# Causal attention in a fused block: scores from bf16 stacks of six products instead of f32r stacks of three, with the weighing last in a unit and another order at the stage's opening

### Which function is being tuned?

```python
h = _rmsnorm(x, ln1_w)
q = (h @ wq.T)...   # NH = 4 heads of HD = 16
k = (h @ wk.T)...   # NKV = 2 heads of HD = 16, each used by two query heads
v = (h @ wv.T)...
q = q * cos + _rotate_half(q) * sin
k = k * cos + _rotate_half(k) * sin
scores = jnp.einsum('bhtd,bhsd->bhts', q, k) / jnp.sqrt(jnp.float32(HD))
scores = jnp.where(causal[None, None], scores, jnp.float32(-1e+30))
att = jax.nn.softmax(scores, axis=-1)
y = jnp.einsum('bhts,bhsd->bhtd', att, v)...
x = x + y @ wo.T
```

### Which lines change?

The stacks become bf16: q and k are each split in three bf16 parts, and six products of parts (`Q_PARTS`, `K_PARTS`, which stood in the file before) take 96 rows; three more rows carry the shift. Each key head has its own 99-row tile. The stacks are made by `stack`, a chain of small operations on GpSimd (on VectorE for the first chunk and the first block). `weigh` moves behind the unit's last score, and the raw scores are interleaved singly. The shift is turned from a tile of its own. The fills of `QS` and `QT` go, `VA` is filled in two parts, the second behind the split of the weights. In the plan the first stack and the third split come earlier.

```diff
--- before.py
+++ after.py
@@ -797,10 +797,24 @@
 
 LEAD = 3
 BLOCKS = [(0, qb) for qb in range(CHUNKS)] + [(1, qb) for qb in reversed(range(CHUNKS))]
-PARTS = 3
-ROWS = PARTS * HD
-SHIFTS = 2
-HALF = 64
+
+
+def stack(eng, chain, src, out, rest, parts):
+
+    def block_of(i):
+        return out[:, :, :, i * HD:(i + 1) * HD]
+
+    first = [parts.index(k) for k in range(3)]
+    for k in range(3):
+        chain.ready()
+        chain.then(eng.tensor_copy(block_of(first[k]), rest if k else src))
+        chain.ready()
+        if k < 2:
+            chain.then(eng.tensor_tensor(rest, rest if k else src, block_of(first[k]), ALU.subtract))
+        for i, part in enumerate(parts):
+            if part == k and i != first[k]:
+                chain.then(eng.tensor_copy(block_of(i), block_of(first[k])))
+    chain.ready()
 
 
 def units_of(n):
@@ -860,9 +874,9 @@
     raw = [(n, u) for n in range(last) for u in range(len(units_of(n)))]
     jobs = causal_jobs()
     ahead = before_block(1)
-    plan = [(None, [], [("split", 0), ("split", 1), ("rows", 0), ("project", 0), ("rope", 0), ("rows", 1),
-                        ("project", 1), ("stack", 0), ("keys", 0), ("query", 0, 0), ("query", 0, 1)]),
-            (None, raw[:ahead], [("rope", 1), ("split", 2), ("keys", 1), ("stack", 1), ("rows", 2),
+    plan = [(None, [], [("split", 0), ("split", 1), ("rows", 0), ("project", 0), ("rope", 0), ("stack", 0), ("rows", 1),
+                        ("project", 1), ("split", 2), ("keys", 0), ("query", 0, 0), ("query", 0, 1)]),
+            (None, raw[:ahead], [("rope", 1), ("keys", 1), ("stack", 1), ("rows", 2),
                                  ("query", 1, 0), ("query", 1, 1), ("project", 2)]),
             (None, raw[ahead:ahead + 2], [("rope", 2), ("shift", 0, 0), ("shift", 0, 1), ("keys", 2), ("stack", 2),
                                           ("split", 3)])]
@@ -892,6 +906,7 @@
              for i, job in enumerate(TURNS)]
     LASTN = len(BLOCKS) - 1
     ALL = before_block(LASTN + 1)
+    FIRST = 2
 
     with ExitStack() as ctx:
         m = Scope(nc, ctx, "ca")
@@ -908,10 +923,14 @@
         direct = m.sb("direct", [P, CT, NH + NKV, HD])
         turned = m.sb("turned", [P, CT, NH + NKV, HD])
         QK = m.sb("QK", [P, TILES, NH + NKV, HD])
-        KS = m.sb("KS", [P, 2, CT, NKV, HALF])
-        QS = m.sb("QS", [P, 3, CT, 2, NKV, HALF])
-        KT = m.sb("KT", [P, BATCH, SEQ], F32R)
-        QT = m.sb("QT", [P, 3, NH, CH], F32R)
+        KS = m.sb("KS", [P, 2, CT, NKV, STACK + SHIFT + 1], BF16)
+        QS = m.sb("QS", [P, 3, CT, NH, STACK], BF16)
+        k_rest = m.sb("k_rest", [P, 2, CT, NKV, HD])
+        q_rest = m.sb("q_rest", [P, 2, CT, NH, HD])
+        shift = m.sb("shift", [P, CT, NH, SHIFT + 1], BF16)
+        left = m.sb("left", [P, CT, NH])
+        KT = m.sb("KT", [STACK + SHIFT, BATCH, NKV, SEQ], BF16)
+        QT = m.sb("QT", [STACK + SHIFT, 3, NH, CH], BF16)
         VA = m.sb("VA", [P, TILES, NKV, VW])
         probs = m.sb("probs", [P, 2, NH, CH])
         peaks = m.sb("peaks", [P, CT, NH, CHUNKS])
...
@@ -958,6 +974,8 @@
         squares_made = m.sem("squares_made")
         sums_made = m.sem("sums_made")
         dve_chain = m.sem("dve_chain")
+        pool_chain = m.sem("pool_chain")
+        turned_bf16 = pX[:].bitcast(BF16)
         block = ctx.enter_context(nc.Block())
 
         def wait_taken(eng, i):
@@ -974,6 +992,38 @@
         def tiles_of(n):
             b, qb = BLOCKS[n]
             return slice(b * BT + qb * CT, b * BT + (qb + 1) * CT)
+
+        def rope(eng, chain, p):
+            b, c, tiles = chunk_of(p)
+            own = slice(c * CT, (c + 1) * CT)
+            half = HD // 2
+            wait_taken(eng, TURN["project", p])
+            if p:
+                eng.wait_ge(roped, p)
+            eng.tensor_tensor(direct[:], qk[:, p % 2, :, :, :], bcast(cos[:, own, :], 2, NH + NKV),
+                              ALU.mult).then_inc(products_made, 1)
+            for lo, hi in ((0, half), (half, 0)):
+                eng.tensor_tensor(turned[:, :, :, lo:lo + half], qk[:, p % 2, :, :, hi:hi + half],
+                                  bcast(sin[:, own, lo:lo + half], 2, NH + NKV), ALU.mult).then_inc(products_made, 1)
+            eng.wait_ge(products_made, 3 * p + 3)
+            eng.tensor_tensor(QK[:, tiles, :, :], direct[:], turned[:], ALU.add).then_inc(roped, 1)
+            eng.wait_ge(roped, p + 1)
+            if p:
+                eng.wait_ge(ks_made, p)
+            if p >= 2:
+                wait_ready(eng, ("keys", p - 2))
+            stack(eng, chain, QK[:, tiles, NH:NH + NKV, :], KS[:, p % 2, :, :, :], k_rest[:, p % 2, :, :, :], K_PARTS)
+            eng.sem_inc(ks_made, 1)
+
+        def stack_queries(eng, chain, n):
+            b, qb = BLOCKS[n]
+            eng.wait_ge(roped, chunk_order(b, qb) + 1)
+            if n:
+                eng.wait_ge(qs_made, n)
+            if n >= 3:
+                wait_ready(eng, ("query", n - 3, 1))
+            stack(eng, chain, QK[:, tiles_of(n), 0:NH, :], QS[:, n % 3, :, :, :], q_rest[:, n % 2, :, :, :], Q_PARTS)
+            eng.sem_inc(qs_made, 1)
 
         @block.tensor
         def _(pe):
@@ -1003,20 +1053,30 @@
             def turn_keys(p):
                 turn_free(("keys", p))
                 pe.wait_ge(ks_made, p + 1)
-                for t in range(CT):
-                    last = pe.transpose(pX[:, t * P:(t + 1) * P], KS[:, p % 2, t, :, :].rearrange("p k e -> p (k e)"),
-                                        ident[:])
+                for kv in range(NKV):
+                    for t in range(CT):
+                        col = (kv * CT + t) * P
+                        last = pe.transpose(turned_bf16[0:STACK + SHIFT, col:col + P],
+                                            KS[:, p % 2, t, kv, 0:STACK + SHIFT], identb[:])
                 last.then_inc(turn_ready, 1)
 
-            def turn_queries(kind, n, i):
-                turn_free((kind, n, i))
-                if kind == "query":
-                    pe.wait_ge(qs_made, n + 1)
-                else:
-                    pe.wait_ge(shift_made, n + 1)
-                for t in range(CT):
-                    last = pe.transpose(pX[:, t * P:(t + 1) * P], QS[:, n % 3, t, i, :, :].rearrange("p k e -> p (k e)"),
-                                        ident[:])
+            def turn_queries(n, half):
+                turn_free(("query", n, half))
+                pe.wait_ge(qs_made, n + 1)
+                for h in range(2):
+                    for t in range(CT):
+                        col = (h * CT + t) * P
+                        last = pe.transpose(turned_bf16[0:STACK, col:col + P], QS[:, n % 3, t, 2 * half + h, :], identb[:])
+                last.then_inc(turn_ready, 1)
+
+            def turn_shift(n, half):
+                turn_free(("shift", n, half))
+                pe.wait_ge(shift_made, n + 1)
+                for h in range(2):
+                    for t in range(CT):
+                        col = (h * CT + t) * P
+                        last = pe.transpose(turned_bf16[STACK:STACK + SHIFT, col:col + P],
+                                            shift[:, t, 2 * half + h, 0:SHIFT], identb[:])
                 last.then_inc(turn_ready, 1)
 
             def turn_output(n):
@@ -1053,27 +1113,27 @@
                     wait_taken(pe, TURN["keys", chunk_order(b, c)])
                 if r and h % 2 == 0:
                     pe.wait_ge(raw_free, 2 * r + h // 2 - 1)
-                last = pe.matmul(pM[:, h, 0:keys], QT[:, n % 3, h, t * P:(t + 1) * P],
-                                 KT[:, b, c * CH:c * CH + keys], start=True, stop=not diag)
+                last = pe.matmul(pM[:, h, 0:keys], QT[0:STACK, n % 3, h, t * P:(t + 1) * P],
+                                 KT[0:STACK, b, h // 2, c * CH:c * CH + keys], start=True, stop=not diag)
                 if diag:
                     last = pe.matmul(pM[:, h, t * P:keys], identb[:], masks[:, 1, :], start=False, stop=True)
                 if h % 2:
                     last.then_inc(raw_ready, 1)
 
-            def scores(n, u, hh):
+            def scores(n, u, h):
 
                 e = before_block(n) + u
                 b, qb = BLOCKS[n]
                 c, t = units_of(n)[u]
                 q0 = t * P if c == qb else 0
-                if u == 0 and hh == 0:
+                if u == 0 and h == 0:
                     wait_taken(pe, TURN["shift", n, 1])
-                if 4 * e + hh >= 2:
-                    pe.wait_ge(probs_made, 4 * e + hh - 1)
-                last = pe.matmul(pS[:, hh % 2, q0:CH], KT[:, b, (c * CT + t) * P:(c * CT + t + 1) * P],
-                                 QT[:, n % 3, hh, q0:CH], start=True, stop=c != qb)
+                if 4 * e + h >= 2:
+                    pe.wait_ge(probs_made, 4 * e + h - 1)
+                last = pe.matmul(pS[:, h % 2, q0:CH], KT[:, b, h // 2, (c * CT + t) * P:(c * CT + t + 1) * P],
```

(151 more changed lines are left out.)

### What did one profiled run look like?

One profiled execution on the slowest core, in us unless ns is written; L12 is line 12 of the kernel. 1 busy time (PEld: TensorE's weight loads), 2 busy tenths in 40 slices (PEclk: granted clock), 3 DMA queues, 4 the chain that ended last, 5 costly groups with the idle time before them and its releaser, 6 DMA issues. The chain is left out here.

```text
span 2473.6 us, 34983 instructions
## 1 busy us (share of the span) xinstructions
PE 2181.2 (88%) x10820; PEld 1415.9 (57%) x10820; DVE 1572.4 (64%) x1902; ACT 1470.7 (59%) x2195; POOL 629.2 (25%) x804
## 2 busy tenths in 40 slices
PE   5489999969999983799999999999999997559998
PEld 2368888857888862455555544444444444535555
DVE  4667777766777764567776767666555543836555
ACT  4367777747777761456666667677777764124333
POOL 3213324251324232222212200000000000236666
PEclk9589999969999995899999999999999997579999
DMA  3000000000000000000000000000000001078976
GB/s 79 0 1 0 0 0 0 0 0 0 0 0 0 0 0 10 1 1 1 1 1 1 1 1 1 1 1 1 1 1 1 1 1 33 0 151 162 172 166 113
DMA packets 41704, 55.85 MB, mean 23 GB/s; under 512 B 16768, under 2 KB 18176, under 8 KB 41600
## 3 DMA queue, kind: packets, MB, share of 16 engines
q1 hardware_dynamic: 40880, 54.35, 10.8%
q10 hardware_dynamic: 720, 0.13, 0.0%
HBM read 52.10 MB, written 2.36 MB: 22 GB/s over the span
## 5 line engine op out<-in xcount | busy, mean ns | idle before, releaser
L1303 DVE TENSOR_REDUCE ca.peaks<-ca.pM 128x2 f32<-128x1024 f32 (+3 forms) x576 | 643.7, 1135 | 389.7 <-PE ca.pM L1056 234.3
L1168 ACT ACTIVATE ca.probs<-ca.pS 128x512 f32<-128x512 f32 (+3 forms) x1152 | 627.6, 563 | 321.1 <-PE ca.pS L1073 212.1
L1073 PE MATMUL ca.pS<-ca.QT,ca.KT 128*128 128x512 f32 (+3 forms) x1152 | 499.5, 442 | 36.3 <-ACT ca.QT L1159 19.3
L1073 PEld LDWEIGHTS ca.pS<-ca.QT,ca.KT 128*128 128x128 f32 x1152 | 218.1, 191 | 355.4 <-ACT ca.probs L1168 313.8
L1056 PE MATMUL ca.pM<-ca.KT,ca.QT 128*128 128x512 f32 (+3 forms) x1152 | 379.1, 407 | 19.5 <-DVE ca.peaks L1303 17.1
L573 ACT ACTIVATE ga.attn<-ga.pS 128x1024 f32<-128x1024 f32 x256 | 263.6, 1030 | 156.1 <-PE ga.pS L498 139.2
L722 DVE TENSOR_TENSOR ga.attn_lo<-ga.attn,ga.attn_hi 128x1024 fp32r<-128x1024 f32 x256 | 313.9, 1226 | 35.5
L1092 PE MATMUL ca.pO<-ca.probs,ca.VA 128*32 128x512 f32 (+3 forms) x2304 | 289.5, 575 | 0.1
L575 ACT ACTIVATE ga.attn<-ga.attn 128x1024 f32<-128x1024 f32 x256 | 271.6, 1061 | 30.1
L718 DVE CAST ga.attn_hi<-ga.attn 128x1024 fp32r<-128x1024 f32 x256 | 179.9, 703 | 164.8 <-ACT ga.attn L575 164.7
L1056 PEld LDWEIGHTS ca.pM<-ca.KT,ca.QT 128*128 128x128 f32 x1152 | 217.9, 197 | 51.5 <-DVE ca.peaks L1303 25.4
(11 more groups left out here) (228 smaller groups left out, 2983.9 us busy)
## 6 DMA issues: line engine op xcount, KB each, us to landing
ex.wb<-wd SPq DMA_DIRECT2D x96, 160.0 KB
ex.wb<-wd SPq DMA_DIRECT2D x48, 256.0 KB
ex.wb<-wd SPq DMA_DIRECT2D x32, 224.0 KB
ex.wb<-wd SPq DMA_DIRECT2D x80, 64.0 KB
tok.x<-x SPq DMA_DIRECT2D x16, 256.0 KB, 8.5
out<-all.H SPq DMA_DIRECT2D x16, 128.0 KB, 5.5
ro.raw<-w SPq DMA_DIRECT2D x4, 340.0 KB, 5.4
ex.wb<-wd SPq DMA_DIRECT2D x32, 28.0 KB
```

The source lines that it names most:

```text
L1073: last = pe.matmul(pS[:, hh % 2, q0:CH], KT[:, b, (c * CT + t) * P:(c * CT + t + 1) * P], QT[:, n % 3, hh, q0:CH], start=True, stop=c != qb)
L1168: act.activation(probs[:, e % 2, hh, q0:CH], pS[:, hh % 2, q0:CH], ACT.Exp, scale=float(HD) ** -0.5).then_inc(probs_made, 1)
L1303: dve.tensor_reduce(peaks[:, t, 2 * k:2 * k + 2, c:c + 1].rearrange("p h c -> p (h c)"), pM[:, 2 * k:2 * k + 2, 0:keys], AX.X, ALU.max).th ...
```

### What were the times without the change?

| what | value |
|---|---|
| time, median of 3 | 2479.02 us |
| profiled execution: time, span | 2475.42 us, 2473.6 us |
| PE busy | 2181.2 us, 88% |
| DVE busy | 1572.4 us, 64% |
| ACT busy | 1470.7 us, 59% |
| POOL busy | 629.2 us, 25% |
| exponentials, L1168 | x1152, 563 ns each, 627.6 us |
| row maxima, L1303 | x576, 1135 ns each, 643.7 us |
| weighing, L1092 | x2304, 289.5 us |

### Faster or slower?

The edit saved 2.5% of the run time.

The kernel after takes 2418.68 us (median of 4 runs, 2412.29 to 2427.67) against 2480.72 us before: 0.9754 of the time, 95% interval 0.9716 to 0.9792. The profiled execution took 2415.14 us with a span of 2413.3 us.

What follows compares the result with a forecast made beforehand. The prediction took a ScalarE-TensorE loop, not either engine's throughput, as the bound: 2479 - 55 (loop) - 12 (opening) + 5 (evictions, stacks) = 2417 us, lowered to 2412 for ScalarE running on; 8 in 10 between 2375 and 2450.

Steps and rivals of the forecast that it cites:

- the loop: Stage's repeating unit: score, two exponentials, score, weighing between ScalarE and TensorE; 3.12 us forecast against 3.3.
- The term per plain unit: Score loop: the f32r weight load of 0.19 us, exposed twice, about halves; about 0.2 us off each unit.
- The number of units that gain: Attention stage: about 0.2 us saved in each of 288 units, 55 us in all.
- units with extra raw scores gain less: Stage units with extra raw scores: they lean on VectorE and gain less; no size given.
- the new order the same loop: TensorE's order in a unit: weighing goes last, but the loop stays score, two exponentials, score, weighing.
- The allowance of 5 us: ScalarE in the stage: later weighing may let it run on a little more, taking 2417 us to 2412.
- the prediction's term for the fills ahead of the split of the weights: Opening: query-tile and V fills leave the path before the weight split; 12 us less, if the weights have landed.
- booked that work on VectorE as a gain: Opening: first stack on VectorE offsets 5 of the 10 us given back to key evictions and GpSimd operations.
- Late stacks, the way to the other side: Key and query turns: late GpSimd stacks stall TensorE some 5 us in each of 28; 2490 us; slower 0.06.
- the 0.5 us of the prediction: Key evictions on ScalarE become twice as wide, costing 16 times some 0.5 us.

### Why the time fell, and by less than it could

**The main cause is the bf16 stacks, by way of a loop of latencies.** With the bf16 stacks and the opening of the change but TensorE's order of before, the kernel took 2398.37 us, 0.9689 of the kernel before on its chip (0.9673 to 0.9706). With the new order alone on f32r stacks it took 2492.4 us, 1.0072 (1.0055 to 1.0089). The whole change measured 0.9754 (0.9716 to 0.9792), 2418.68 us. So the stacks, with the opening, bring more than the whole gain and the order gives part of it back. In the traces of the kernel with the order of before, the stage behind its first exponential is 68.1 us shorter than before and the opening 6.5 us; so the stacks bring most. The forecast for the whole change was 2412 us, with 8 in 10 between 2375 and 2450.

**The prediction named the loop, and the loop was right.** It said that neither engine's throughput binds a unit of 3.3 us, but a chain: from a score product over two exponentials to the product that gets the freed bank, then the weighing, then the next score. In the traces after the change a plain unit (one that also makes the raw scores of one later unit and has no turn) took 2.95 us round this chain, with ScalarE busy for 2.16 of it. The products themselves kept their pace (0.22 us from start to start, about 0.23 before); a score's weight load fell from 191 to 98 ns. The Trainium skill, "TensorE: Matmul & The Clock Gate", section "LDWEIGHTS (loading the stationary operand)", gives a load of P columns about P/1.2 ns, an estimate of 107 ns for 128 columns; the trace agrees for bf16, and the f32r load took twice as long as a 16-bit one.

**The term per plain unit was too small.** The prediction took 0.2 us off each unit; 0.36 us went. The weight loads and the score's latency account for 0.20 of it: 0.54 to 0.49 us from score to exponential, and 0.21 to 0.06 us from the moment that a bank is free to the score's product (0.16 forecast). The other 0.16 us were not in the sum, which kept 1.24 us for the two exponentials in the loop; they took 1.08, 0.54 apiece instead of 0.62. Before the change, two raw products stood between the first score and the second, which started late (each of these rows holds two products):

```profile
1604.69 0.62 PE L1056 MATMUL ca.pM<-ca.KT,ca.QT 128*128 128x512 f32 x2
...
1605.15 0.89 PE L1073 MATMUL ca.pS<-ca.QT,ca.KT 128*128 128x512 f32 x2
```

The first exponential had started at 1604.89 and ended at 1605.49, and the second score, 0.40 us long, was ready only at 1605.55. After the change the second score is in its bank before the first exponential ends (1480.80 against 1481.06). That this part belongs to the interleaving is shown twice: with f32r stacks and the new order a plain unit fell from 3.31 to 3.16 us (four exponentials in 2.28 us, 2.48 before), and with bf16 stacks and the weighing last, raw scores in pairs gave 3.11 us where single ones gave 2.94.

**The number of units that gain was too large.** The prediction spread the 0.2 us over all 288 units, for 55 us, and the stage did lose 54.7 us. But 40.6 us of that come from 121 plain units (0.34 us each on average). The units with key, query and output turns went from 3.66 to 4.15, 4.23 to 4.20 and 3.55 to 4.16 us and lost 13.3 us together; units with shift turns gained 8.8 and all others 18.6. The prediction also held that units with extra raw scores gain less: the six with two raw units and no turn went from 4.72 to 3.85 us, the largest gain of all. The total matched because the errors cancelled; that was luck, and the match doesn't confirm the split.

**What took it back is the weighing last, and the prediction called the new order the same loop.** In a plain unit that is so. A turn is a set of transposes on TensorE whose result another engine copies out of the accumulation banks. In a unit with a query turn, the transposes stand behind the weighing, reach ScalarE when it has been idle for 0.97 us, and its copy of 1.02 us holds up the next unit. With the turns and the extra raw scores put ahead of the weighing and nothing else moved, the same copy ran under the weighing, a query unit measured in both went from 4.06 to 3.39 us, and the kernel took 2381.92 us, 0.9638 of the kernel before (0.9615 to 0.9662). That is 1.2% of the time below the change as made, with plain units unchanged at 2.94 us. The allowance of 5 us that the prediction made for a ScalarE that runs on under the late weighing had the wrong sign over the kernel as a whole.

**The output units are mostly a matter of the clock.** VectorE takes their turn, so that the account above doesn't cover them. At the full granted clock they rose by 0.2 us (3.22 to 3.28 us before, 3.43 to 3.44 after), an estimate of 3 of their 8.5 us over 14 units; the rest comes from five units that a stretch at half the clock touches after the change, three before. With bf16 stacks and the order of before they took 3.05 us at the full clock, with the turns ahead of the weighing 3.38 to 3.40. Why they lose the 0.2 us was not tried.

**The weighing's neighbours matter as well.** With the raw scores still single but the weighing moved to mid-unit, a plain unit took 3.32 us and the kernel 0.984 of before: the two raw products next to the weighing came into the loop. With the raw scores in pairs and the weighing last, the kernel took 0.989 of before. Single raw scores with the weighing last, or pairs with it in the middle, are each better than the mixed forms.

**The opening gave 7.3 us, not 12.** That is the prediction's term for the fills ahead of the split of the weights. They did lie on the path, and putting them back (with the shorter bf16 ones) brought the first exponential 6.3 us later. The 12 us left out what moved behind the split. In the kernel after:

```profile
947.91 3.04 DVE L1307 MEMSET ca.VA<- 128x3584 f32 x1 [0.92 <-DVE ca.wolo L348]
...
951.41 0.69 DVE L1315 CAST ca.xT<-ca.pX 128x512 fp32r<-128x512 f32 x1
...
954.92 0.56 DVE L1003 TENSOR_TENSOR ca.direct<-ca.qk,cw.cos 128x384 f32<-128x384 f32 x1 [2.81 <-ACT ca.qk L1206]
...
960.59 0.29 DVE L810 CAST ca.QS<-ca.q_rest 128x256 bf16<-128x256 f32 x1
961.06 0.69 DVE L1315 CAST ca.xT<-ca.pX 128x512 fp32r<-128x512 f32 x1 [0.17 <-DVE ca.QS L810]
```

The rest of V's fill (3.04 us) now stands before the first cast of the transposed rows, which still came 10.6 us earlier, counted from the first fill (7.6 us behind it instead of 18.1). The first rotation and stacks on VectorE (954.92 to 960.88) stand before the second cast, and it came only 5.6 us earlier. The prediction booked that work on VectorE as a gain; here it used up some 5 us of what the fills had freed. Stack and rotation back on GpSimd were not tried alone.

**Late stacks, the way to the other side, did not occur.** No wait of TensorE for GpSimd in this stage shows in the list of waits of the kernel after, and GpSimd was busy for 150 of the stage's 1023 us (107 of 1077 before). The key eviction grew from 0.59 to 1.02 us, near the 0.5 us of the prediction, some 7 us in all for 16.

### What carries over to other kernels?

Where two engines hand a small set of buffers back and forth, write down the loop with the trace's start times and ask of each instruction whether it stands in it; an exposed weight load or one product in the wrong place counts there for every unit (0.2 us of 3.3 for the loads here, 0.4 for two raw products), while the busy shares hardly tell. Side work that another engine must finish is issued ahead of the long block that this engine can do alone, so that the two overlap. Count plain and special units apart, since a gain in one can hide a loss in the other. And look up the granted clock of the units compared: one of 5.84 us here was slow by its clock and not by its order.

### What was not expected of the hardware?

Four exponentials of 128x512 that take 0.60 us each when started alone took 2.16 us in a row, 0.54 apiece, when the next score was already there. Their recorded lengths stayed at 0.59 to 0.60 us; the second and the fourth start 0.10 us before the record of the one ahead of them ends, the third 0.01 us before.

The granted clock dropped for a few microseconds at the start of the tenth block in the kernel after (stretches of the span; PE, PEld, DVE, ACT, POOL busy us; then granted clock, DMA share, GB/s):

```profile
1655.00:1659.00 4.00, 2.26 (x20) 0.85 (x17) 1.10 (x1) 2.72 (x5) 0.00 (x0) 0.97 0.00 0
1659.00:1664.00 5.00, 5.00 (x21) 1.44 (x24) 2.23 (x2) 3.77 (x7) 0.00 (x0) 0.50 0.00 0
...
1666.00:1671.00 5.00, 5.00 (x29) 1.75 (x26) 4.84 (x8) 3.40 (x7) 0.00 (x0) 1.00 0.02 3
```

The granted clock was 0.50 from 1659 to 1664, that is 1.2 GHz instead of 2.4, and the weighing there took 1.94 us instead of 1.07. Before it, from 1655 to 1659, TensorE had been busy for 2.26 of 4 us, behind shift turns whose eviction it waited for. The unit with the output turn that ran there took 5.84 us, and 3.27 in the kernel before, where the same place (1696 to 1701 us) kept a clock of 1.00. In all the stage spent 49 us at half the clock after and 28 before. From the third block on, the units in such stretches took some 9 us more than the median of their kind after (13 units) and 4 before (8 units), an estimate from the starts of the exponentials. What part such drops have in the spread of the runs stays open.
